# Two-layer graph network: beta added in layer 0, layer 1's normalisation ended by two fused VectorE operations

**Profile.** One profiled execution on the slowest core, in us unless ns is written; L12 is line 12 of the kernel. 1 busy time (PEld: TensorE's weight loads), 2 busy tenths in 40 slices (PEclk: granted clock), 3 DMA queues, 4 the chain that ended last, 5 costly groups with the idle time before them and its releaser, 6 DMA issues.

```text
span 3171.7 us, 72484 instructions
## 1 busy us (share of the span) xinstructions
PE 2610.4 (82%) x11566; PEld 1502.6 (47%) x11567; DVE 2189.8 (69%) x4797; ACT 1527.9 (48%) x4133; POOL 2150.8 (68%) x2074
## 2 busy tenths in 40 slices
PE   6887999884189999999999997677777888888887
PEld 3334676552045555555555554344444444444554
DVE  7786765545765666666666676667777887777776
ACT  2330000001155555555566665666677776666664
POOL 3556777777277777777777764777777776656551
PEclk9997998876599999999999999657899999999999
DMA  4553443320177777777777775777777777766663
GB/s 113 142 144 91 124 122 101 80 70 7 27 221 206 206 220 214 224 230 228 231 244 237 232 230 182 204 204 204 215 222 230 229 232 212 222 190 208 202 192 99
DMA packets 237137, 570.24 MB, mean 180 GB/s; under 512 B 69163, under 2 KB 69164, under 8 KB 236970
## 3 DMA queue, kind: packets, MB, share of 16 engines
q0 software_dynamic: 137984, 412.77, 45.7%
q10 hardware_dynamic: 65538, 132.16, 12.8%
q1 hardware_dynamic: 33576, 24.88, 2.8%
HBM read 515.71 MB, written 52.54 MB: 179 GB/s over the span
## 4 chain that ended last, share of the span: by engine, by line
PE 36%; issue 18%; POOL 13%; DMA 11%; DVE 11%; DVEq 4%; ACT 3%; ACTq 2%; SPq 0%; POOLq 0%
PE banks L1065 11%; POOL es_r L639 10%; PE banks L1101 9%; DMA g_ring<-h_tab,idx_ring 8%; PE banks L1136 5%; PE banks L1145 5%; POOL g_ring L658 4%; PE banks L964 2%; DVE st L1210 1%; DMA xt<-x 1%; PE banks L1067 1%; DVE coef L1685 1%; DMA es_r<-es_tab,st_i 1%; DVE ohr_rest L1451 1%; DVEq L320 1%
## 5 line engine op out<-in xcount | busy, mean ns | idle before, releaser
L658 POOL DMA_INDIRECT g_ring<-h_tab,idx_ring x1568 | 1614.0, 1029 | 692.6 <-issue 416.1
L1065 PE MATMUL banks<-msg,oh_rest 128*128 x1560 | 855.4, 637 | 69.8 <-DVE oh_rest L1451 55.3
L753 ACT ACTIVATE msg<-g_ring,coef (+1 forms) x1572 | 418.2, 336 | 284.8 <-SPq L569 169.7
L1101 PE MATMUL banks<-ex_buf,ohr_rest 128*128 x780 | 410.7, 526 | 165.6 <-DVE ohr_rest L1451 164.9
L830 ACT ACTIVATE ex_buf<-g_ring (+1 forms) x393 | 415.3, 1057 | 170.6 <-SPq L575 131.0
L639 POOL DMA_INDIRECT es_r<-es_tab,st_i x392 | 407.9, 1041 | 129.2 <-issue 125.6
L1067 PEld LDWEIGHTS banks<-ex_buf,oh_rest 128*128 128x128 f32 x1560 | 296.5, 190 | 373.2 <-issue 373.2
L1605 DVE TENSOR_TENSOR msg<-g_ring,coef (+1 forms) x393 | 377.5, 961 | 138.3 <-SPq L569 89.5
L1451 DVE TENSOR_SCALAR oh_rest<-iod,dst_e 128x128 f32<-128x128 f32 x780 | 235.9, 311 | 213.4 <-PE banks L1067 180.8
L1683 DVE TENSOR_TENSOR coef<-g_ring,ex_buf (+1 forms) x393 | 272.4, 693 | 122.4 <-ACT banks L833 93.1
L1101 PE MATMUL banks<-coef,ohr_rest 128*128 x780 | 338.2, 434 | 0.0
(11 more groups left out here) (196 smaller groups left out, 3122.8 us busy)
## 6 DMA issues: line engine op xcount, KB each, us to landing
ex_buf<-node_tab ACTq DMA_DIRECT2D x49, 512.0 KB
g_ring<-h_tab,idx_ring POOLq DMA_INDIRECT x1568
xt<-x ACTq DMA_DIRECT2D x94, 256.0 KB, 3.6
h_tab<-ho SPq DMA_DIRECT2D x49, 256.0 KB, 3.0
ex_buf<-low_rows ACTq DMA_DIRECT2D x49, 256.0 KB
x_tab<-hn ACTq DMA_DIRECT2D x49, 256.0 KB, 3.9
h_tab<-ho ACTq DMA_DIRECT2D x49, 256.0 KB
ho<-h_tab ACTq DMA_DIRECT2D x49, 256.0 KB, 4.4
```

The source lines that it names most:

```text
L658: pool.indirect_dma_start(g_ring[:, k * GW + t * DIM:k * GW + (t + 1) * DIM], None, table, bass.IndirectOffsetOnAxis(ap=idx_ring[:, 2 * m ...
L753: last = act.activation(msg[:, bass.ds((u % WEIGHED) * GW + col, HEAD_DIM)], g_ring[:, bass.ds((u % RING) * GW + col, HEAD_DIM)], ACT.Copy ...
L1065: mm(ps[k][:, :], one_hot[:, :], msg[:, bass.ds((u % WEIGHED) * GW + t * DIM, DIM)], start=start, stop=True, skip_group_check=True)
L1101: last = mm(ps[k][:, :], one_hot[:, :], part[:, bass.ds((u % SPLIT) * GW + t * DIM, DIM)], start=start and part is hi_r, stop=True, skip_g ...
```

**Starting point.**

| what | before |
|---|---|
| time, median of 3 | 3166.85 us |
| profiled execution: time, span | 3173.55 us, 3171.7 us |
| TensorE busy | 2610.4 us (82%) |
| VectorE busy | 2189.8 us (69%) |
| ScalarE busy | 1527.9 us (48%) |
| GpSimd busy | 2150.8 us (68%) |
| layer 0: addition of x on VectorE (L1634) | 49 x 673 ns |
| layer 1: bn_stats on VectorE (L1210) | 49 x 692 ns |
| layer 1: additions of beta and of x1 (L1696, L1699) | 49 x 693 ns, 49 x 692 ns |
| layer 1: reciprocal (L1218), negated mean (L1220) | 49 x 156 ns, 49 x 160 ns |

**Reference program.**

```python
deg = jnp.maximum(jax.ops.segment_sum(jnp.ones(dst.shape, jnp.float32), dst, num_segments=6250), 1.0)
h = jnp.maximum(_layernorm(x, axis=-1), 0.0)
x = x + _L0_gnn_ref(h, edge_attr_8, src, dst, ...)   # attention: softmax per destination, 8 heads
h = jnp.maximum(_layernorm(x, axis=-1), 0.0)
x = x + _L1_gnn_ref(h, src, dst, deg, W_self, W_neigh, bias, gamma, beta)

def _L1_gnn_ref(x, edge_src, edge_dst, deg, W_self, W_neigh, bias, gamma, beta):
    h_self = jnp.einsum('nd,od->no', x, W_self)
    neigh_mean = segment_sum(x[edge_src], edge_dst) / deg
    h = h_self + jnp.einsum('nd,od->no', neigh_mean, W_neigh) + bias
    mu = jnp.mean(h, axis=-1, keepdims=True)
    var = jnp.mean(jnp.square(h - mu), axis=-1, keepdims=True)
    return (h - mu) * jax.lax.rsqrt(var + 1e-5) * gamma + beta
```

**Patch.** Layer 0 adds beta to x1 on VectorE, into the idle tile `mT`, and stores that in place of x1; the moments are still taken of x1. VectorE waits for the layer 1 weights and rows before layer 0 instead of behind it. Layer 1 then ends a tile with `(y - mean) * gamma` from PSUM and `that * rs + (x1 + beta)`; the copy on ScalarE, the negated mean, and the separate multiplication and additions are gone. `n_yn` now comes from VectorE, and in `between1` the final operations of d-4 stand ahead of the moments of d-3.

```diff
             def normalise0(d, k):
                 act.wait_ge(f_rr, d + 1)
-                wait(act, x1_out[k], 8 * (d - k))
                 ...
             def sqrt0(d, k):
                 ...
-                act.dma_start(x1_tab[bass.ds(d * P, P), :], hn[k][:, :]).then_inc(x1_out[k], 16)
+                act.wait_ge(f_xb, d + 1)
+                act.dma_start(x1_tab[bass.ds(d * P, P), :], mT[k][:, :]).then_inc(x1_out[k], 16)
...
-            def normalise1(d, k):
-                act.wait_ge(n_nm, d + 1)
-                wait(act, y_out[k], 8 * (d - k))
-                act.activation(yo[k][:, :], ps[6 + k][:, :], ACT.Identity, bias=nm[k][:, :],
-                               scale=rs[k][:, :]).then_inc(n_yn, 1)
...
             def between1(d, k, lo):                      # ScalarE
-                if in_tiles(d - 4):
-                    normalise1(d - 4, k)
...
             def moments0(d, k):                          # VectorE
                 tt(hn[k][:, :], hn[k][:, :], xt[k][:, :], ALU.add).then_inc(f_x1, 1)
                 dve.wait_ge(f_x1, d + 1)
+                wait(dve, x1_out[k], 8 * (d - k))
+                tt(mT[k][:, :], hn[k][:, :], row_beta[:, :], ALU.add).then_inc(f_xb, 1)
                 stats(hn[k][:, :], k, f_st, f_mv, d)
...
             for u in range(AHEAD + 1):
                 weigh(u)
+            dve.wait_ge(s_w1, 80)
             new_numbers(0, 0)
             hot_first(0, 0, 0, 0, oh_first, hot_f0, done_f0)
...
             def final1(d, k):
+                dve.wait_ge(n_sd, d + 1)
+                dve.reciprocal(rs[k][:, :], sd[k][:, :]).then_inc(n_rs, 1)
+                wait(dve, y_out[k], 8 * (d - k))
+                stt(yo[k][:, :], ps[6 + k][:, :], mv[k][:, 0:1], row_gamma[:, :], ALU.subtract, ALU.mult).then_inc(n_yn, 1)
+                dve.wait_ge(n_rs, d + 1)
                 dve.wait_ge(n_yn, d + 1)
-                tt(yo[k][:, :], yo[k][:, :], row_gamma[:, :], ALU.mult).then_inc(n_g, 1)
-                dve.wait_ge(n_g, d + 1)
-                tt(yo[k][:, :], yo[k][:, :], row_beta[:, :], ALU.add).then_inc(n_b, 1)
-                dve.wait_ge(n_b, d + 1)
                 dve.wait_ge(x1l[k], 8 * (d - k) + 16)
-                tt(yo[k][:, :], yo[k][:, :], xt[k][:, :], ALU.add).then_inc(n_o, 1)
+                stt(yo[k][:, :], yo[k][:, :], rs[k][:, :], xt[k][:, :], ALU.mult, ALU.add).then_inc(n_o, 1)

             def between1(d, k):                          # VectorE
-                if in_tiles(d - 3):
-                    moments1(d - 3, 1 - k)
                 if in_tiles(d - 4):
                     final1(d - 4, k)
                 if in_tiles(d - 3):
-                    scale_and_shift(1 - k, n_mv, n_sd, n_rs, n_nm, d - 3)
+                    moments1(d - 3, 1 - k)
```

More of the change, by code:

```diff
@@ L260, in gnn_kernel @@
         h1_out = [sem(f"h1_out{k}") for k in range(2)]
-        f_r9 = sem("f_r9"); f_rr = sem("f_rr"); f_w = sem("f_w"); f_x1 = sem("f_x1"); f_st = sem("f_st")
+        f_r9 = sem("f_r9"); f_rr = sem("f_rr"); f_w = sem("f_w"); f_x1 = sem("f_x1"); f_xb = sem("f_xb"); f_st = sem("f_st")
         f_mv = sem("f_mv"); f_sd = sem("f_sd"); f_rs = sem("f_rs"); f_nm = sem("f_nm"); f_h1 = sem("f_h1")
@@ L272, in gnn_kernel @@
         m_one = sem("m_one"); m_self = sem("m_self"); m_y = sem("m_y"); n_st = sem("n_st"); n_mv = sem("n_mv")
-        n_sd = sem("n_sd"); n_rs = sem("n_rs"); n_nm = sem("n_nm"); n_yn = sem("n_yn"); n_g = sem("n_g")
-        n_b = sem("n_b"); n_o = sem("n_o")
+        n_sd = sem("n_sd"); n_rs = sem("n_rs"); n_yn = sem("n_yn"); n_o = sem("n_o")
         o_in = sem("o_in"); o_v = sem("o_v"); o_pe = sem("o_pe"); o_flag = sem("o_flag")
```

**Effect.** The kernel now needs 1.5% more time.

The changed kernel takes 3219.92 us (median of 4 runs, 3216.72 to 3225.71) against 3173.17 us for the kernel before in the 4 runs beside it: a ratio of 1.0152, with a 95% interval of 1.0115 to 1.0188. It is slower by 1.5%, about 47 us. The forecast was 3159 us.

A forecast was written before the change was run, and what follows sets the result against it. The prediction took gathers to bound layer 0's stretch and early layer 1, and TensorE to bound later layer 1. Its sum was 3167 - 10 - 2.5 + 5, about 3159 us, 8 times in 10 between 3130 and 3188.

The forecast's parts named there:

- The addition in layer 0 costs nothing, since the gathers set the pace there: Layer 0: one added VectorE addition a tile, about 0.69 us or 34 us in all, hidden under the gathers' bound.
- Gathers slowed beside the addition, 0 to 7 us: Layer 0: GpSimd's gathers may run slower beside VectorE's added addition, costing 0 to 7 us.
- The added wait for layer 1's weights costs 0 to 10 us, once: Start of layer 0: VectorE's wait for layer 1 weights before the first one-hot may cost 0 to 10 us, once.
- Two fused operations at 0.69 us: Layer 1 tile end: VectorE's two new operations priced at 0.69 us each, saving 0.85 us a tile, 42 us over 49.
- That saving is worth 0.3 us a tile over the later tiles, 10 us, and early in the layer it is slack: Layer 1: mostly slack in the first third; over some 30 later tiles worth 0.3 us a tile, 10 us.
- The bias product just fits behind the first fused operation: Layer 1 tile end: VectorE's first fused operation ends near 2544.3 us, just before TensorE's bias product starts at 2544.61.
- The way to a slower kernel that the forecast had thought strongest: Slow fused operations or TensorE stalled 0.8 us in each of 49 layer 1 tiles, plus 10 us at start: near 3204 us.
- The moments come 1.7 us later, which slack swallows: Layer 1: moments, ScalarE's square root and splitting come 1.7 us later; slack ahead of TensorE's third pair should swallow it.
- The tail shortens by about 2.5 us: End of layer 1: the last tile's tail gets about 2.5 us shorter.

**Why the prediction was wrong.**

It forecast 3159 us, 14 us under the kernel before; the kernel took 3220 us, 47 us over the kernel before in the runs beside it. The main cause is work added to VectorE in layer 0 at a place where TensorE was already waiting for VectorE: in the 31 short tiles at the end of layer 0 the addition of beta cost 19.5 us, and with it alone taken away that part of the layer came back to its old length within 0.1 us. A stall at the start cost another 14 us, and the fused ending of layer 1's tiles 12 us. By the ratios to the kernel before, the addition is 0.61%, the stall 0.44% and the fused ending 0.40%, together 1.45 of the 1.52% lost; the two first are differences of ratios and open by some 0.4% each, and it is the traces that make them sharp.

**"The addition in layer 0 costs nothing, since the gathers set the pace there."** This is the step that failed first. The sum behind it was 737 us of gathers and 702 gaps of 0.30 us, 947 of 1000 us. It is right as an average over a stretch that holds two kinds of tiles. In the 17 long tiles, with many pairs each, the gathers do set the pace: GpSimd's idle time was 101 us with and without the change, and no loss there is shown to be the addition's. (The changed kernel lost 5.7 us in them, but a kernel without the addition lost 5.3 us too; in both the mean gather was slower, 1062 and 1065 ns against 1051.) In the 31 short tiles they do not: GpSimd itself waited 28.6 us for VectorE's messages, up to 2.5 us at a time, and 58.5 us after the change. What ended last in each short tile was another thing: the one-hots of the third pair, which VectorE builds only after the whole node work of a tile, and for which TensorE waited 0.7 to 0.8 us before the change. An operation of 0.69 us put in front of them made that 1.2 to 1.4 us, and nearly every tile from 17 on got 0.6 to 0.9 us longer. The Trainium skill's page "VectorE: DVE Perf Modes" (section "The TRN2 errata — SBUF-src ops pay a fixed extra latency per instruction") gives an fp32 addition of 512 elements 691 ns. The trace agrees, with 0.69 us, so the size of the operation was never in doubt, only whether it counts.

**"Gathers slowed beside the addition, 0 to 7 us."** None is shown: in the short tiles the mean gather took 1049 ns with the addition and 1073 before the change, and in the long ones the slower gathers came without the addition too. The page "GPSIMD Engine Reference" of the Trainium skill (section "Specifications") names contention between GpSimd and VectorE instructions with two SBUF inputs. The added instruction is of that kind, and no loss from it shows in these means.

**"The added wait for layer 1's weights costs 0 to 10 us, once."** The mechanism was right and the size too small. VectorE idled 13.71 us, and tile 0 was 14.2 us late. With the wait moved to the first addition that needs it, tile 0 was 0.6 us early. The sum took 5 us for this wait and the slower gathers together, without saying how.

**"Two fused operations at 0.69 us."** They took 0.73 and 0.76 us, and 0.20 us lay between them in one tile looked at. VectorE still does 0.7 us less a tile in layer 1, not the 0.85 forecast: the saving was real as work.

**"That saving is worth 0.3 us a tile over the later tiles, 10 us, and early in the layer it is slack."** This missed too, and by its sign. With the fused ending alone, layer 0 and the start as before, the kernel took 1.0040 times the time before (1.0025 to 1.0054), 12 us more. In that form TensorE's waits for VectorE's one-hots in layer 1 fell from 98.7 to 96.2 us only, while its waits in all came to 148 us against 141 before. So the work taken off VectorE was hardly on the path. In the trace of the whole change 7.3 of the 11 us were lost in the first 24 of the layer's tiles, where nothing was expected to move.

**"The bias product just fits behind the first fused operation."** Nearly. It was held in 12 of 49 tiles, for 4.3 us in all. How narrow this is was seen when the moments were put back ahead of the final operations: the bank came free 0.9 us later, TensorE waited in 40 tiles, 35.2 us in all, and the kernel went to 3240.8 us. Nearly as much again was clock: over the layer the products of the self term took 214.7 us, against 187.8 with the final operations first, and in one tile behind such a wait the granted clock was 0.57 of full and they took 5.18 us instead of 3.60. The way to a slower kernel that the forecast had thought strongest, a stall of 0.8 us in each of the 49 tiles, is thus what that order does. It is not what made the kernel of the change slow.

**"The moments come 1.7 us later, which slack swallows."** No run speaks against it, and none settles it. ScalarE waited 255 us for them instead of 147, but a form in which it never waited for them took 1.0032 times the time before (1.0018 to 1.0046). That is no clear change from 1.0040, with room for some us.

**"The tail shortens by about 2.5 us."** It shortened by 3.2 us.

What stays open is most of layer 1's 12 us. In the trace of the whole change TensorE's waits in layer 1 come to 145.8 us against 140.6 before, and it was busy 780.5 us against 775.4 with the same number of products. Of the waits 4.3 us are for the bank. Of the busy time 3.5 us more are the products of the self term, 188.1 us instead of 184.6, which were slowed by the clock in 13 tiles instead of 11. Only two of the 13 stood behind a wait for the bank, so that this wait costs clock in this form is not shown. Why TensorE waited longer in front of a tile's first products (47.6 us against 41.7, and 48.0 with the fused ending alone) was not found, and moving the moments or the square root gave nothing beyond the intervals.

**What to carry to other kernels.**

An engine that is busy for 95% of a stretch is not yet what ends last in each tile, above all where the stretch holds tiles of different sizes. Before work is moved onto an "idle" engine, look in the timeline of each kind of tile for the place where it will stand, and for who waits right behind it. Here another engine already waited there for 0.7 us, and an operation of 0.69 us cost 0.63 us in each short tile; in the long tiles, where the gathers set the pace, no cost of it is shown. A wait for a load goes in front of the first instruction that needs the load, not in front of the loop; and whoever takes over the release of a PSUM bank must be about as early as the engine that released it before. When two forms are measured in different groups of runs, compare their ratios to the kernel beside them: here the medians alone would have made the addition 26 us instead of 19.

**What the runs showed of the hardware.**

Short idle times of TensorE can cost more than their length. In the kernel with the moments first, an idle time of 1.15 us and one of 0.79 us with 1.2 us of work between them were followed by 4 us at a granted clock of 0.57, close to the lower of the two levels (1.2 and 2.4 GHz), and eight products took 5.18 us instead of 3.60. In the next tile, 0.62 and 0.78 us of idle time were followed by 3.60 us, so not every such gap is punished. Nor is a longer one: in the same tile of layer 1, TensorE stood idle for 1.51 us before the change and 1.40 us after it, and the granted clock of the next 3.5 us was 1.00 and 0.53. The Trainium skill, in "TensorE: Matmul & The Clock Gate" (section "Part 1: The HAM clock gate"), says that an idle TensorE falls to 1.2 GHz. The trace agrees with the level, and here TensorE had also worked between the idle times. The same section of the Trainium skill says that the same kernel has a different number of slow products from run to run. The traces agree: in four kernels with the same layer 1 (the whole change, the early wait taken away, the addition taken away, and both), the eight products of the self term took clearly longer than 3.60 us (3.8 to 5.3) in 13, 10, 14 and 15 of the 49 tiles.
